# The MLP's row statistics, normalised rows, transposes and first two units made inside the attention's tail

## What was changed

Statistics of row tiles 0 to 8, their shift, the blocks 0 and 1 of normalised rows and their transposes move into the attention's last steps; the transposes are done by DMA straight into `ln2`, and VectorE alone then applies scale and bias in place. The matmuls of units 0 and 1, with gelu and product, come before the attention's last output projection. All transposes of blocks 2 and 3 are by DMA too. The w2 loads stand four blocks further ahead of the w1 loads. The tables of the rotation are loaded into the buffer that also holds their product with q and k scale; `wo` moves under the MLP's w2 and h2, so its next load waits for the last w2 product; `ln2` has its data at column 16 in place of 1.

```diff
 # sp_attn (SyncE)
+                if h == 1 and t in (9, 13):
+                    self.sp_shift(e, cl, t // 4 - 2)
+                if h % 2 == 1 and NT - 2 <= t:
+                    n = (t - NT + 2) * 4 + h // 2 - 1
+                    if 0 <= n < 7:
+                        self.sp_nT(e, cl, n // 4, n % 4)
+        self.sp_nT(e, cl, 1, 3)
...
+    def sp_nT(self, e, cl, b, i4):
+
+        s, n = self.sems, cl * NT + 4 * b + i4
+        if b == 2 and i4 == 0:
+            e.wait_ge(s["bnd"], cl + 1)
+            e.wait_ge(s["mm1"], (2 * cl + 1) * NU)
+        e.wait_ge(s["nrmB"], n + 1)
+        e.wait_ge(s["nrmA"], n + 1)
+        col = 16 + b % 2 * 512 + i4 * 128
+        e.dma_start_transpose(out=self.ln2[:, :, col:col + 128], in_=self.nrm[:, i4, :]).then_inc(s[f"nT{i4}"], 16)
 # pool_aw (GpSimd)
+        if cl % 2:
+            e.wait_ge(s["mm2"], 16 * cl)
+        for c in range(4):
+            e.dma_start(out=self.wo[:, c, :], in_=self.fwo[l, c * 128:(c + 1) * 128, :]).then_inc(s["wo"], 16)
 # pool_attn (GpSimd)
+                if h == 0 and t == NT - 2:
+                    e.wait_ge(s["a_v"], g0 + NT)
+                if h % 2 == 0 and t in (NT - 2, NT - 1):
+                    self.pool_nrm(e, cl, t - NT + 2, h // 2)
                 if h % 2 and t == NT - 2:
-                    e.wait_ge(s["a_v"], g0 + NT)
                     self.pool_w1(e, cl, h // 2, h // 2 + 1)
 # pool_mlp (GpSimd)
-        self.wait_stage(e, st_mlp(cl))
+        e.wait_ge(s["a_wo"], 2 * (cl + 1) * NT)
+        e.dma_start(out=self.w2b[42:44, NH - 1, :], in_=self.b2hl[l]).then_inc(s["w2"], 16)
         nw = W1B
-        for b in range(2):
-            self.pool_nrm(e, cl, b)
         for j in range(NH):
-            nw = self.pool_w1(e, cl, nw, W1B + j + 1)
+            if j >= 4:
+                nw = self.pool_w1(e, cl, nw, W1B + j - 3)
             wj = wj_of(j)
             e.dma_start(out=self.w2b[0:wj, j, :], in_=self.fw2[l, 128 * j:128 * j + wj, :]).then_inc(s["w2"], 16)
-        e.dma_start(out=self.w2b[42:44, NH - 1, :], in_=self.b2hl[l]).then_inc(s["w2"], 16)
 # pe_attn (TensorE)
                 if h in (2, 5) and 0 <= t - 2 < NT:
+                    if h == 5 and t == NT:
+                        self.pe_unit(e, cl, 0, 0)
                     self.pe_wo(e, cl, t - 2, h // 5)
...
+        self.pe_unit(e, cl, 0, 1)
         for oh in range(2):
             self.pe_wo(e, cl, NT - 1, oh)
 # pe_mlp (TensorE)
-        for k in range(4):
-            self.pe_lnpair(e, cl, 0, k)
...
-                if g == 0 and tt in LN_TILE:
-                    b, k = LN_TILE[tt]
-                    self.pe_lnpair(e, cl, b, k)
-                    self.pe_lnpair(e, cl, b, k + 1)
 # dve_attn (VectorE)
+                if h == 7 and 4 <= t < 13:
+                    self.dve_stat(e, cl, t - 4)
+                if h == 7 and t in (9, 13):
+                    self.dve_block(e, cl, t // 4 - 2)
+                if h % 2 == 0 and t in (NT - 2, NT - 1):
+                    self.dve_nrm(e, cl, t - NT + 2, h // 2)
+                if h == 6 and t == NT - 1:
+                    self.dve_ln2(e, cl, 0)
+        self.dve_ln2(e, cl, 1)
+        self.dve_unit(e, cl, 0, 0)
+        self.dve_unit(e, cl, 0, 1)
         for oh in range(2):
             self.dve_res(e, cl, NT - 1, oh)
...
+        for i4 in range(4):
+            e.wait_ge(s[f"nT{i4}"], 16 * (cl * 4 + b + 1))
+        for fc in range(NF):
+            v = self.ln2[:, fc, 16 + b % 2 * 512:528 + b % 2 * 512]
+            i = e.tensor_scalar(v, v, self.lg_pp[:, l * 8 + fc:l * 8 + fc + 1], self.lb_pp[:, l * 8 + fc:l * 8 + fc + 1], ALU.mult, ALU.add)
+        i.then_inc(s["ln2"], 1)
 # act_attn (ScalarE)
+                if h == 0 and t in (10, 14):
+                    self.act_rs(e, cl, t // 4 - 2)
+        self.act_unit(e, cl, 0, 0)
+        self.act_unit(e, cl, 0, 1)
```

More of the change, by code:

```diff
@@ L223, in place @@
         self.eps5, self.nhalf, self.tiny = (self.cc[:, i:i + 1] for i in range(3))
+        self.qsb = p.put("qsb", [128, 2, 2, 64], BF16)
+        self.Q = p.put("Q", [128, 4, NT, 2], F32)
+        self.bst = p.put("bst", [128, 2, 12], F32)
+        self.mu = p.put("mu", [128, 4, 8], F32)
+        self.rs = p.put("rs", [128, 4, 8], F32)
+        self.dif = p.put("dif", [128, 4, 8], F32)
+        self.bnd = p.put("bnd", [128, NF, 1], BF16)
         work = p.off
@@ L234, in place @@
             raise ValueError("w1b and nrm lie under wqkv")
-        self.ln2 = m.put("ln2", [128, NF, 1025], BF16)
+        self.ln2 = m.put("ln2", [128, NF, 1040], BF16)
+        self.cq = a.put("cq", [128, 4, NT * 64], BF16)
+        self.c1 = a.put("c1", [128, 1024], F32)
+        self.c2 = a.put("c2", [128, 1024], F32)
+        if a.off > m.off:
+            raise ValueError("only tables and products of the rotation lie under ln2")
         a.off = m.off
-        self.qsb = a.put("qsb", [128, 2, 2, 64], BF16)
-        m.off = a.off
-        n = Region(nc, m.off, "n")
+        self.kf = a.put("kf", [128, 4, T], BF16)
+        self.v1 = a.put("v1", [128, NT, FH * 65], BF16)
+        self.ex = a.put("ex", [128, NEX, 1280], BF16)
+        n = Region(nc, a.off, "n")
         self.xio = n.put("xio", [128, 3, D], F32)
@@ L248, in place @@
         self.qf = a.put("qf", [128, 2, 1024], BF16)
-        self.ex = a.put("ex", [128, NEX, 1280], BF16)
         self.at = a.put("at", [128, NAT, 1280], BF16)
+        self.wo = a.put("wo", [128, 4, 1024], BF16)
         self.mx = a.put("mx", [128, 8], F32)
-        self.c1 = a.put("c1", [128, 1024], F32)
-        self.c2 = a.put("c2", [128, 1024], F32)
         self.qs = a.put("qs", [128, 1024], F32)
@@ L269, in place @@
         self.gbf = m.put("gbf", [128, 3, 512], BF16)
+        if a.off > m.off - 3072:
+            raise ValueError("gbf lies beside the attention's buffers")
         q = Region(nc, work, "l")
@@ L423, in wait_aw, with sp_shift @@
             e.wait_ge(self.sems["mm1"], cl * 2 * NU)
-    def sp_mlp(self, e, cl):
[L427 to L436, removed]
+    def sp_shift(self, e, cl, b):
+        s, Q = self.sems, self.Q
+        t0, t1 = 4 * b, 4 * b + 4
+        e.wait_ge(s["m_st"], cl * NT + min(t1 + 1, NT))
+        e.dma_start(out=Q[0:127, 1, t0:t1, :], in_=Q[1:128, 0, t0:t1, :]).then_inc(s[f"m_sh{b}"], 16)
+        up = min(t1, NT - 1)
+        e.dma_start(out=Q[127:128, 1, t0:up, :], in_=Q[0:1, 0, t0 + 1:up + 1, :]).then_inc(s[f"m_sh{b}"], 16)
+        e.dma_start(out=Q[1:128, 2, t0:t1, :], in_=Q[0:127, 3, t0:t1, :]).then_inc(s[f"m_sh{b}"], 16)
+        dn = max(t0, 1)
+        e.dma_start(out=Q[0:1, 2, dn:t1, :], in_=Q[127:128, 3, dn - 1:t1 - 1, :]).then_inc(s[f"m_sh{b}"], 16)
+    def sp_nT(self, e, cl, b, i4):
[7 more added lines that the diff above has]
+        e.dma_start_transpose(out=self.ln2[:, :, col:col + 128], in_=self.nrm[:, i4, :]).then_inc(s[f"nT{i4}"], 16)
+    def sp_mlp(self, e, cl):
+        self.sp_shift(e, cl, 2)
+        self.sp_shift(e, cl, 3)
+        for b in (2, 3):
+            for i4 in range(4):
+                self.sp_nT(e, cl, b, i4)
     def sp_reload(self, e, n, src):
@@ L558, in pool_mlp @@
         s, l = self.sems, cl % 2
-        self.wait_stage(e, st_mlp(cl))
+        e.wait_ge(s["a_wo"], 2 * (cl + 1) * NT)
+        e.dma_start(out=self.w2b[42:44, NH - 1, :], in_=self.b2hl[l]).then_inc(s["w2"], 16)
         nw = W1B
-        for b in range(2):
-            self.pool_nrm(e, cl, b)
         for j in range(NH):
-            nw = self.pool_w1(e, cl, nw, W1B + j + 1)
+            if j >= 4:
+                nw = self.pool_w1(e, cl, nw, W1B + j - 3)
             wj = wj_of(j)
             e.dma_start(out=self.w2b[0:wj, j, :], in_=self.fw2[l, 128 * j:128 * j + wj, :]).then_inc(s["w2"], 16)
-        e.dma_start(out=self.w2b[42:44, NH - 1, :], in_=self.b2hl[l]).then_inc(s["w2"], 16)
+        nw = self.pool_w1(e, cl, nw, NH + 2)
+        for i4 in range(4):
+            self.pool_nrm(e, cl, 2, i4)
         nw = self.pool_w1(e, cl, nw, NH + W1B)
-        self.pool_nrm(e, cl, 2)
-        self.pool_nrm(e, cl, 3)
+        for i4 in range(4):
+            self.pool_nrm(e, cl, 3, i4)
         self.pool_w1(e, cl, nw, 2 * NH)
@@ L588, in pool_w1, with nrm_free, pool_nrm @@
         return nw
[L590 to L601, removed]
+    def nrm_free(self, e, cl, b, i4):
+        if cl or b:
+            e.wait_ge(self.sems[f"nT{i4}"], 16 * (cl * 4 + b))
+    def pool_nrm(self, e, cl, b, i4):
+        s, t = self.sems, 4 * b + i4
+        self.nrm_free(e, cl, b, i4)
+        e.wait_ge(s["m_rs"], cl * 4 + b + 1)
+        e.tensor_scalar(self.nrm[:, i4, 512:1024], self.X[:, t * D + 512:(t + 1) * D],
+                        self.mu[:, b, 4 + i4:5 + i4], self.rs[:, b, 4 + i4:5 + i4], ALU.subtract, ALU.mult).then_inc(s["nrmB"], 1)
     def pool_lin(self, e):
@@ L776, in pe_wo, with pe_unit @@
         i.then_inc(s["a_wo"], 1)
+    def pe_unit(self, e, cl, g, u):
+        s = self.sems
+        cg, (j, th) = cl * 2 + g, UNITS[u]
```

(160 more changed lines are left out.)

59 lines of the change are left out of this document (8 added, 51 removed).

## The computation

```python
def _layer(x, wqkv, qs, ksc, wo, lg, lb, w1, b1, w2, b2):
    h = shift_token(x)                 # second half of each row comes from the row before
    q, k, v = jnp.split(h @ wqkv, 3, axis=-1)
    ...                                # l2norm, rotary, local attention of window 512, 8 heads
    x = x + o @ wo
    h = shift_token(x)
    mu = h.mean(-1, keepdims=True)
    var = h.var(-1, keepdims=True)
    h = (h - mu) / jnp.sqrt(var + 1e-05) * lg + lb
    h = h @ w1 + b1
    a, g = jnp.split(h, 2, axis=-1)
    h = a * jax.nn.gelu(g, approximate=False)
    x = x + h @ w2 + b2
    return x

x = x + 0.5 * ffn(layernorm(x))        # ffn: two of these layers
x = x + linear_attention(layernorm(x))
x = x + 0.5 * ffn(layernorm(x))        # two more
```

## Where the time went without the edit

| | |
|---|---|
| timed runs, us | 4170.92 median, 3967.30 lowest, 4344.12 highest |
| profiled execution, us | 3966.72 |
| its span on the slowest core, us | 3965.2 |
| TensorE matmul busy | 3109.6 us, 78% |
| VectorE, ScalarE, GpSimd busy | 42%, 27%, 26% |
| granted TensorE clock, mean of that core | 0.897 of full speed |
| DMA queues, share of 16 engines | 33.3% (software, GpSimd's), 22.8% (hardware, SyncE's) |

### Its profile

One profiled execution on the slowest core, in us unless ns is written; L12 is line 12 of the kernel. 1 busy time (PEld: TensorE's weight loads), 2 busy tenths in 40 slices (PEclk: granted clock), 3 DMA queues, 4 the chain that ended last, 5 costly groups with the idle time before them and its releaser, 6 DMA issues.

```text
span 3965.2 us, 53483 instructions; the slowest of 8 cores (3950.5 to 3965.2 us)
## 1 busy us (share of the span) xinstructions
PE 3109.6 (78%) x17632; PEld 1477.9 (37%) x17632; DVE 1646.1 (42%) x2887; ACT 1075.0 (27%) x1706; POOL 1014.3 (26%) x1035
## 2 busy tenths in 40 slices
PE   0884889998849899847899228749899887599994
PEld 0442334444424344324444014424444344244441
DVE  6785312217843122233555268733221387332212
ACT  2562211206622112023333036511111265121110
POOL 2432331214423312022110124323212243232210
PEclk9996999999959999967999659879999998699997
DMA  7786872736959736142000518919357289293634
GB/s 143 115 143 77 87 85 22 71 59 114 156 63 96 75 32 61 48 88 38 1 1 1 138 23 147 152 20 125 41 54 88 41 147 148 28 118 34 59 34 170
DMA packets 913236, 311.34 MB, mean 79 GB/s; under 512 B 879126, under 2 KB 879382, under 8 KB 912972
## 3 DMA queue, kind: packets, MB, share of 16 engines
q0 software_dynamic: 394272, 137.63, 33.3%
q1 hardware_dynamic: 518700, 170.29, 22.8%
HBM read 304.68 MB, written 16.79 MB: 81 GB/s over the span
## 4 chain that ended last, share of the span: by engine, by line
PE 61%; DMA 10%; DVE 8%; SPq 7%; issue 5%; ACT 4%; POOL 3%; DVEq 0%; ACTq 0%; POOLq 0%
PE PS L832 30%; PE PS L821 16%; DMA a_at<-a_ex 4%; PE PS L723 3%; SPq L386 3%; PE PS L975 2%; POOL m_nrm L599 2%; PE PS L1001 2%; DMA n_xio<-x 2%; ACT a_ex L1455 1%; SPq L402 1%; DVE a_mx L1134 1%; SPq L399 1%; PE PS L989 1%; DMA a_ofm<-a_otm 1%
## 5 line engine op out<-in xcount | busy, mean ns | idle before, releaser
L832 PE MATMUL PS<-m_ln,m_w1b 128*128 128x512 bf16 x5504 | 1214.2, 383 | 14.8 <-DVE m_ln L1252 7.8
L832 PEld LDWEIGHTS PS<-m_ln,m_w1b 128*128 128x128 bf16 x5504 | 541.3, 99 | 682.1 <-issue 45.3
L821 PE MATMUL PS<-m_w2b,m_h 128*128 128x512 bf16 (+1 forms) x2816 | 631.7, 383 | 40.2 <-DMA m_w2b<-b2hl 40.2
L1186 DVE SCALAR_TENSOR_TENSOR m_h<-PS,c_b1a,m_gbf 128x512 bf16<-128x512 f32 (+1 forms) x352 | 264.1, 750 | 885.3 <-ACT m_gbf L1478 885.3
L723 PE MATMUL PS<-a_wqkv,a_xs 128*128 128x512 bf16 x1536 | 408.1, 395 | 258.9 <-DMA a_xs<-a_cast 253.6
L586 POOL DMA_DIRECT2D m_w1b<-fw x352 | 310.8, 892 | 964.1 <-PE PS L832 939.4
L1478 ACT ACTIVATE m_gbf<-PS,c_b1g 128x512 bf16<-128x512 f32 (+1 forms) x352 | 241.8, 687 | 968.5 <-PE PS L832 968.4
L1134 DVE TENSOR_REDUCE a_mx<-PS 128x1 f32<-128x640 f32 (+4 forms) x512 | 377.2, 737 | 182.0 <-PE PS L748 178.9
L1455 ACT ACTIVATE a_ex<-PS,a_mx 128x640 bf16<-128x640 f32 (+4 forms) x512 | 371.2, 728 | 274.1 <-DVE a_mx L1134 267.1
L821 PEld LDWEIGHTS PS<-m_w2b,m_h 128*128 128x128 bf16 (+1 forms) x2816 | 267.9, 98 | 396.1 <-issue 98.6
L1198 DVE TENSOR_TENSOR c_X<-PS,c_X 128x512 f32<-128x512 f32 x128 | 82.5, 686 | 567.4 <-PE PS L821 567.4
(11 more groups left out here) (145 smaller groups left out, 2903.7 us busy)
## 6 DMA issues: line engine op xcount, KB each, us to landing
m_w1b<-fw POOLq DMA_DIRECT2D x336, 256.0 KB, 6.0
m_w2b<-fw POOLq DMA_DIRECT2D x84, 256.0 KB, 7.5
n_xio<-x SPq DMA_DIRECT2D x32, 512.0 KB, 4.7
a_wqkv<-fw_qkv POOLq DMA_DIRECT2D x32, 384.0 KB, 18.3
x2spill<-c_X SPq DMA_DIRECT2D x16, 512.0 KB, 29.4
n_xio<-x2spill SPq DMA_DIRECT2D x16, 512.0 KB, 4.9
y<-c_X SPq DMA_DIRECT2D x16, 512.0 KB, 10.2
l_wst<-aw_qkv POOLq DMA_DIRECT2D x24, 256.0 KB, 4.5
```

Source lines behind the costliest of these rows:

```text
L821: i = e.matmul(reg, self.h2[0:kj, j, tt * 128:(tt + 1) * 128], self.w2b[0:kj, j, oh * 512:(oh + 1) * 512], start=(j == 0), stop=(j == NH - 1))
L832: i = e.matmul(reg, w[:, fc, :], self.ln2[:, fc, off:off + 512], start=(fc == 0), stop=(fc == NF - 1))
L1186: e.scalar_tensor_tensor(self.h2[0:wj, j, th * 512:(th + 1) * 512], self.pa[r % 3][0:wj, :], self.b1a_pp[0:wj, l * NH + j:l * NH + j + 1], ...
```

## A guess before measuring

At the handover from attention to MLP TensorE was taken to bound nothing, standing still for normalised rows. Gains 190 + 40 + 30 less 50, 32 and 12 made 166 us off 3966.72: 3800 us, range 3710 to 3920.

## Timing with the edit

Run time went down by 5.9%.

| | before | after |
|---|---|---|
| undisturbed timed runs, us | 3967.3, 3970.8, 3972.3 | 3733.5, 3735.2 |
| profiled execution, us | 3966.72 | 3733.48 |
| its span on the slowest core, us | 3965.2 | 3731.8 |
| TensorE matmul busy, us | 3109.6 (78%) | 3043.0 (82%) |
| granted clock, mean of that core | 0.897 | 0.919 |

The ratio after to before is 0.9406, 95% interval 0.9379 to 0.9433: 5.9% faster, about 235 us. In many executions of every kernel here the cores of one die ran at a lower clock than those of the other, and such a run took up to 11% longer; all comparisons leave these runs out, and where only such a profile exists, the cores of that die.

The account below looks back on a forecast made before the run.

Parts of the forecast that it names:

- The opening: At the four attention-to-MLP handovers: TensorE's wait for normalised rows (39 us a layer) and low-clock work (9 us) go, 190 us gained.
- The tail's transposes: In each attention's tail: eight transposes of 3.3 us, about half exposed, 50 us back; last transpose and its scaling, 12 us.
- The w2 wait: At the first use of w2 in the MLP: loading w2 ahead removes TensorE's wait, 40 us gained.
- TensorE's transposes off the MLP: TensorE's transposes go, 43.3 us busy; the groups outside the opening, eleven of sixteen a layer, give 30 us.
- Statistics in the attention: In VectorE's stream in the attention: nine statistics and two blocks add some 16 us a layer, half exposed, 32 us back.

## Afterwards

### Why the prediction was right, and which terms were mis-sized

The prediction was 3800 us, 3710 to 3920, and faster; measured were 3734 us. The direction was right, and so was the mechanism that carries most of it; the gain was 235 us where 166 were forecast. The main cause of the outcome is that TensorE no longer stands still at the four handovers from attention to MLP: with the opening alone put back behind the attention, and all else kept, the kernel took 3860 us, 126 us more. The second cause is the order of the w2 loads: put back alone, they cost 59 us (3791 to 3796 us).

- **The opening, forecast 190 us.** From the end of the last output projection to the third unit of w1 products the kernel before took 232.5 us in four layers. Two units at full clock are 28 of these, so about 205 us could go, and did: all of it is under the attention. From the last qkv matmul to the third unit the kernel gained 186 us, because the attention's tail grew by 19. The forecast was nearly right. With the opening alone put back only 126 us are lost, because there it is 13 us a layer shorter than it was before, and the attention gets back the 20 us that the added work costs it.
- **The tail's transposes, forecast 62 us back (50 for queueing, 12 for the last one).** This is the step that failed. The prediction took a tail with full DMA engines and charged half of each transpose's 3.3 us to the end. With copies of 16 columns in place of the eight transposes the kernel took 3721 us, so they cost 13 us, 10 of them in the tail; behind the last one nothing is lost, as from the third to the eleventh unit TensorE has no idle time. The attention's own transposes were not delayed by the eight beside them: the last twelve of a layer landed in 4.2 us before and 4.1 after (medians over all cores and layers). Why they were not is open.
- **The w2 wait, forecast 40 us.** It was worth 59. The wait itself is 41 to 45 us; a further 8.4 us is w2 products at a low clock after it, 319.2 us against 310.8 without the wait. The Trainium skill, "TensorE: Matmul & The Clock Gate", Part 1, describes that idle time of TensorE brings its clock down and that work must run again before it comes back; this trace agrees, with 0.76 granted in the window behind the wait and 1.00 without the wait.
- **TensorE's transposes off the MLP, forecast 30 us.** The forecast took the mean busy time of all 512 for the 352 that lay outside the opening's standstill. But a group of eight that took 1.01 us in the opening, at 0.50 of the clock, took 0.45 us at 1.00, and 44 such groups are 20 us. The trace bears this out: the first half's w2 stretch lost 23 us, of which 8.4 are the clock of the item above, so that 15 us are left. Between the third and eleventh unit 14 us went, but 9 of these come back when the opening alone is put back, so only 4 can be the transposes. That makes 19 us, by this account and not by a run of its own.
- **Statistics in the attention, forecast 32 us back.** The attention lost 22 us, but the reason given does not carry it. Without the nine statistics 6 us of the stretch came back and nothing in the kernel's time (3735 us). A larger part was the shift: its four small DMAs fill SyncE's queue for 3.2 us ahead of a transpose that TensorE waits for, and issued by GpSimd they give 11 us back in the attention and 8 in the tail, 12 us of the kernel in its one run. The prediction looked at VectorE's busy share alone and not at the queue. It also put the added work on VectorE at 16 us a layer, where nine statistics at 1.3 us are 12, and two blocks of four operations of 0.17 us little more than 1. The Trainium skill, "Perfetto Trace Analysis", What "DMA-bound" means, names the issuing engine's sequencer, solid with DMA slices, as a bound of its own beside the DMA engines; the trace agrees for this stretch, with seven issues back to back for 7.5 us in the chain.
- **Not forecast: the move of wo.** Its buffer now lies under the MLP's, so its load waits for the last w2 product and stands ahead of the next attention's first cast. That took 5 us at each of two places and 3 us at the start; with the load behind the first casts the kernel took 3715 to 3717 us, 18 us less, of which 7 us lie in the middle attention and are not explained.

Stage by stage the change gives 205 us (the opening), 14 (third to eleventh unit) and 64 (w2's wait and products); back come 19 in the tail, 22 in the attention and 13 around its start. That is 229, where the median core's span fell by 231 us and the kernel's time by 235. The forecast fell short chiefly by the 49 us of transposes that did not cost what they were charged, and the 19 us of w2. The other errors (15 us on the opening and 10 on the attention to the one side; 11 on TensorE's transposes, 8 for the second shift and 13 for wo to the other) nearly cancel, and that is luck.

Open: what makes the opening, where it does stand behind the attention, 13 us a layer shorter than before (114.7 to 101.5), the DMA transposes or the new order of its two blocks; what takes the rest of the attention's 22 us; and whether the tail can be freed of the w1 loads that still fill the DMA engines while TensorE is busy 17.7 of 40 us.

### What to carry to other kernels

Where a stage opens with a chain of short work on other engines while TensorE stands still, and the rows it needs are ready long before, place that chain in the steps of the stage before: here it brought 126 of 3860 us, and the cost of the added transfers was an eighth of their durations summed (13 of 106 us). Ask of an added transfer what comes to stand behind it in its issuing queue: four DMAs of 4 KB or less, issued ahead of a transpose that TensorE waits for, cost more of the attention (11 us) than nine statistics of 1.3 us (6 us). Read the busy time of a group together with the clock that it ran at: eight transposes were worth 1.01 us at the low clock and 0.45 us at the full one. When a buffer moves, ask which wait its load inherits and what stands behind that load in the list; and issue the loads that a stage needs last ahead of those that wait for a slot.

### What the runs showed of the hardware

- A wait of some 11 us ahead of a run of w2 products lengthened these by 2.1 us, with 0.76 of the clock granted in the window in which they began; without the wait the clock stayed at 1.00.
- In the attentions of the changed kernel a small SBUF to SBUF DMA held SyncE's queue for 0.69 us (median; 0.62 to 0.81 in the chain shown, 1.24 at most), at 4 KB as at a few bytes; the same DMAs issued during the MLP held it for up to 6.0 us. A DMA transpose held it for 1.31 us (median of all; 1.25 to 1.42 in the chain shown, 5.4 at most).
- Beside four loads of 256 KB the first DMA transpose of 128x1024 took 8.25 us to land, where the median of such transposes is 3.3 us.
- Eight transposes of 128x128 on TensorE took 1.01 us where the granted clock read 0.50, and 0.45 us five microseconds later, where it read 1.00.
